# Norm stages of a four-layer vision tower: addition, norm, turn and router product in one unrolled block by groups of four tiles

**Profile.** How to read it: one execution, slowest core, us unless ns; L and a number is a source line. 1 busy time by engine, 2 the same in 40 slices (tenths; PEclk the granted TensorE clock), 3 DMA queues, 4 the chain that set the end, 5 groups by cost and what they waited for, 6 DMA issues and landing times. The chain is left out here.

```text
span 2760.7 us, 45402 instructions
## 1 busy us (share of the span) xinstructions
PE 2111.9 (76%) x13260; PEld 1494.0 (54%) x13260; DVE 1301.2 (47%) x2968; ACT 895.0 (32%) x1852; POOL 729.3 (26%) x728
## 2 busy tenths in 40 slices
PE   9746777884974994977899647776579953999998
PEld 9412224573753883654467312222469843989987
DVE  4349983324554113553112679999522236222222
ACT  1247862222341332332112455554222211221111
POOL 0004540002010452000000027776023421344343
PEclk9658996785885996996899769999689965999999
DMA  7000000000003771000210000000067714777774
GB/s 210 15 0 1 0 0 1 0 0 6 1 0 87 196 205 35 1 0 0 61 58 18 0 0 1 0 0 0 23 199 217 218 30 132 214 220 223 226 202 126
DMA packets 77891, 201.83 MB, mean 73 GB/s; under 512 B 17718, under 2 KB 47289, under 8 KB 69465
## 3 DMA queue, kind: packets, MB, share of 16 engines
q1 hardware_dynamic: 52760, 169.74, 18.7%
q0 software_dynamic: 25056, 31.22, 6.9%
HBM read 179.25 MB, written 22.91 MB: 73 GB/s over the span
## 5 line engine op out<-in xcount | busy, mean ns | idle before, releaser
L1742 POOL DMA_INDIRECT sums<-yblock,put x129 | 206.0, 1597 | 422.5 <-DVE yblock L2005 316.2
L1995 DVE TENSOR_TENSOR hid<-sa,banks 128x512 f32<-128x512 f32 (+1 forms) x183 | 105.9, 579 | 353.1 <-ACT sa L1882 218.4
L1790 PE MATMUL banks<-xTblock,wt 128*128 128x256 f32 (+1 forms) x1464 | 267.9, 340 | 1.9 <-ACT xTblock L1861 1.5
L1815 PE MATMUL banks<-wt,hid 128*128 128x192 f32 x1548 | 268.5, 327 | 0.1
L1882 ACT ACTIVATE sa<-banks 128x512 f32<-128x512 f32 (+1 forms) x183 | 93.2, 509 | 488.2 <-PE banks L1801 449.0
L1815 PEld LDWEIGHTS banks<-wt,hid 128*128 128x128 f32 x1548 | 249.2, 190 | 3.8 <-DVE hid L1995 3.0
L1790 PEld LDWEIGHTS banks<-xTblock,wt 128*128 128x128 f32 x1464 | 235.4, 193 | 24.8 <-issue 1.9
L632 PE MATMUL banks<-g,consts 128*128 128x400 f32 x384 | 184.7, 571 | 60.2 <-DVE g L771 56.2
L740 POOL TENSOR_TENSOR w<-u,spreadB 128x400 f32<-128x400 f32 x192 | 192.9, 1037 | 86.9 <-ACT spreadB L711 86.9
L371 PE MATMUL banks<-consts,xs 100*96 100x100 f32 (+1 forms) x320 | 72.8, 384 | 172.4 <-DVE xs L322 132.9
L1737 POOL DMA_INDIRECT xblock<-table,take x135 | 134.5, 997 | 224.1 <-DVE put L1971 114.2
(11 more groups left out here) (397 smaller groups left out, 3767.8 us busy)
## 6 DMA issues: line engine op xcount, KB each, us to landing
wt<-L3f_packed SPq DMA_DIRECT2D x41, 1152.0 KB, 5.6
wt<-L3f_packed SPq DMA_DIRECT2D x41, 576.0 KB
wt<-L3m_packed SPq DMA_DIRECT2D x20, 1152.0 KB, 5.5
wt<-L_packed SPq DMA_DIRECT2D x20, 579.0 KB
wt<-L3m_packed SPq DMA_DIRECT2D x20, 577.0 KB
wt<-L_packed SPq DMA_DIRECT2D x20, 576.0 KB
pixels<-pixels SPq DMA_DIRECT2D x16, 375.0 KB, 4.0
wu<-L_up SPq DMA_DIRECT2D x8, 576.0 KB, 4.8
```

The source lines that it names most:

```text
L1742: nc.gpsimd.indirect_dma_start(t.sums, bass.IndirectOffsetOnAxis(put[:, q:q + 1], 0), y[:, b % 2, q - column_of_block[b], :], None, comput ...
L1790: nc.tensor.matmul(bank[:, n * j:n * (j + 1)], wt[:, v, cols(base, 2 * p + j)], xT[:, v, 0, 0:n], start=(j == 0), stop=False, skip_group_c ...
L1815: last = nc.tensor.matmul(bankY[s], hid[:, m, 128 * s:128 * (s + 1)], wt[:, v, DOWN_AT + DIM * m:DOWN_AT + DIM * (m + 1)], start=(m == 0 a ...
L1995: nc.vector.tensor_tensor(hid[:, 2 * p:2 * p + 2, 0:n], sa[:, (PAIRS * v + p) % 2, 0:2 * n].rearrange("p (m n) -> p m n", m=2), second[:, ...
```

**Old kernel.**

| | before |
|---|---|
| median of 3 runs | 2768.43 us (2767.41 to 2771.04) |
| span of the profiled execution | 2760.7 us |
| PE busy | 2111.9 us (76%) |
| DVE (VectorE) busy | 1301.2 us (47%) |
| ACT (ScalarE) busy | 895.0 us (32%) |
| POOL (GpSimd) busy | 729.3 us (26%) |

**Computes.**

```python
def _layernorm(x, axis=-1, eps=1e-05):
    m = jnp.mean(x, axis=axis, keepdims=True)
    v = jnp.var(x, axis=axis, keepdims=True)
    return (x - m) / jnp.sqrt(v + eps)
...
h = h + _L0_attn_ref(_layernorm(h), ...)   # state-space mixer
h = h + _L0_ffn_ref(_layernorm(h), ...)    # 8 experts, 1 picked
h = h + _L1_attn_ref(_layernorm(h), ...)   # attention, one head
h = h + _L1_ffn_ref(_layernorm(h), ...)    # norm, 12 heads, norm, 8 experts, 2 picked
h = h + _L2_attn_ref(_layernorm(h), ...)   # 12 heads
h = h + _L2_ffn_ref(_layernorm(h), ...)    # 8 experts with capacity, 2 picked
h = h + _L3_attn_ref(_layernorm(h), ...)   # _rms, state-space mixer, _rms, 8 experts, 2 picked
h = h + _L3_ffn_ref(_layernorm(h), ...)    # 16 experts, 4 picked
...
def _L1_ffn_ref(x, ...):
    h = _layernorm(x, ln1_g, ln1_b)        # a norm of a norm
    ...
    x = x + a
    h2 = _layernorm(x, ln2_g, ln2_b)
    logits = t @ gate_w.T + gate_b         # the router product
...
def _rms(x, g):                            # layer 3, also on top of a norm
    return x * jax.lax.rsqrt(jnp.mean(x * x, axis=-1, keepdims=True) + EPS) * g
```

**Change tried.** Statistics, root, scaling and turning go by groups of four tiles in one unrolled block. `normalise` can take a `source`: then the addition of `add_back` is made in the same block, straight from the stage's output, without the staging copy; and a `gate`: then the router product is made there too. GpSimd scales the tiles in place of VectorE (but for two of the last four). With `second`, the inverse roots of a norm and of the norm of that norm come from one variance; VectorE then scales for turning and GpSimd for keeping. The attention adds its result to `h` on GpSimd inside its loop, where a block of its own did. `route` finds the logits ready in a bank in four of its five calls. Lines of the old functions that are removed are not repeated below.

```diff
+GROUP = 4
+def normalise(t, src, eps, *, source=None, keep=None, second=None, centred=True, gain=None, bias=None, wide=False, gate=None,
+              ones_row=False):
     nc = t.nc
+    DEPTH = 8
+    both = second is not None
+    direct = keep is not None and not both
+    parts = 128 if wide else HALF
     with ExitStack() as st:
...
+        xs = None if direct else t.sbuf("xs", [TILE, DEPTH, LINE if wide else DIM], st)
...
         ident = t.w["ident"]
+        bankA, bankT, bankL = t.bank[0:4], t.bank[4:7], t.bank[7]
+        rows = lambda n: keep[:, n, :] if direct else xs[:, n % DEPTH, :]
+        of = lambda g: slice(GROUP * g, GROUP * (g + 1))
+        whichs = 2 if both else 1
+        last_by_dve = lambda n: not both and n >= TILES - GROUP and n % 2 == 1
+        by_dve = lambda n: sum(last_by_dve(m) for m in range(n + 1))
+        by_pool = lambda n: n + 1 - by_dve(n)
         with t.block() as block:
+            @block.tensor
+            def _(pe):
+                def turn_(n):
+                    if both or last_by_dve(n):
+                        pe.wait_ge(scaled, n + 1 if both else by_dve(n))
+                    else:
+                        pe.wait_ge(kept, by_pool(n))
+                    if n >= 3:
+                        pe.wait_ge(copied, n - 2)
+                    for k in range(2):
+                        last = nc.tensor.transpose(bankT[n % 3][0:parts, TILE * k:TILE * (k + 1)], rows(n)[:, parts * k:parts * (k + 1)],
+                                                   ident[0:TILE, 0:TILE])
+                    last.then_inc(turned, 1)
+                def judge(n):
+                    pe.wait_ge(copied, n + 1)
+                    for k in range(2):
+                        depth = gate[k].shape[0]
+                        experts_ = gate[k].shape[1]
+                        last = nc.tensor.matmul(bankL[0:TILE, experts_ * n:experts_ * (n + 1)], t.xT[0:depth, k, TILE * n:TILE * (n + 1)], gate[k],
+                                                start=(k == 0), stop=(k == 1))
+                    last.then_inc(judged, 1)
+                for g in range(TILES // GROUP + 1):
+                    if source is not None and g < TILES // GROUP:
+                        for n in range(GROUP * g, GROUP * (g + 1)):
+                            if n >= 4:
+                                pe.wait_ge(added, n - 3)
+                            source(n, bankA[n % 4]).then_inc(produced, 1)
+                    if g:
+                        for n in range(GROUP * (g - 1), GROUP * g):
+                            turn_(n)
+                            if gate is not None and n >= 2:
+                                judge(n - 2)
+                if gate is not None:
+                    judge(TILES - 2)
+                    judge(TILES - 1)
             @block.vector
             def _(dve):
+                smalls = 0
+                def one(instruction):
...
+                    smalls += 1
+                    instruction.then_inc(small, 1)
+                    dve.wait_ge(small, smalls)
+                def add(n):
+                    dve.wait_ge(produced, n + 1)
+                    nc.vector.tensor_tensor(src[:, n, :], src[:, n, :], bankA[n % 4][0:TILE, 0:DIM], ALU.add).then_inc(added, 1)
+                def statistics(n):
+                    if source is not None:
+                        dve.wait_ge(added, n + 1)
+                    nc.vector.bn_stats(bn[:, n, :], src[:, n, :]).then_inc(bn_done, 1)
+                def variance(g):
+                    for n in range(GROUP * g, GROUP * (g + 1)):
+                        dve.wait_ge(bn_done, n + 1)
+                        nc.vector.bn_aggr(mv[:, n, :], bn[:, n, :]).then_inc(mv_done, 1)
+                    dve.wait_ge(mv_done, GROUP * (g + 1))
+                    mean, spread = mv[:, of(g), 0], mv[:, of(g), 1]
+                    if centred:
+                        nc.vector.tensor_scalar(shift[:, of(g)], mean, -1.0, None, ALU.mult)
+                        if both:
+                            nc.vector.tensor_scalar(var[:, 0, 1, of(g)], spread, 1.0 + second, eps * second, ALU.mult, ALU.add)
+                        nc.vector.tensor_scalar(var[:, 0, 0, of(g)], spread, eps, None, ALU.add).then_inc(var_done, 1)
+                    else:
+                        one(nc.vector.tensor_tensor(shift[:, of(g)], mean, mean, ALU.mult))
+                        nc.vector.scalar_tensor_tensor(var[:, 0, 0, of(g)], shift[:, of(g)], eps, spread, ALU.add, ALU.add).then_inc(var_done, 1)
+                def invert(g):
+                    dve.wait_ge(root_done, g + 1)
+                    nc.vector.reciprocal(inv[:, 0:whichs, of(g)], var[:, 1, 0:whichs, of(g)]).then_inc(inverted, 1)
+                def scale(n):
+                    if not direct and n >= DEPTH:
+                        dve.wait_ge(turned, n - DEPTH + 1)
+                    at = slice(n, n + 1)
+                    which = 1 if both else 0
+                    if wide:
+                        nc.vector.tensor_scalar(rows(n)[:, DIM:LINE], src[:, n, 128:DIM], shift[:, at], inv[:, which, at], ALU.add, ALU.mult)
+                    if centred:
+                        nc.vector.tensor_scalar(rows(n)[:, 0:DIM], src[:, n, :], shift[:, at], inv[:, which, at], ALU.add, ALU.mult).then_inc(scaled, 1)
+                    else:
+                        nc.vector.tensor_scalar(rows(n), src[:, n, :], inv[:, which, at], None, ALU.mult).then_inc(scaled, 1)
+                def settle(g):
+                    invert(g)
+                    mine = [n for n in range(GROUP * g, GROUP * (g + 1)) if both or last_by_dve(n)]
+                    if mine:
+                        dve.wait_ge(inverted, g + 1)
+                    for n in mine:
+                        scale(n)
+                for g in range(TILES // GROUP):
+                    first = GROUP * g
+                    for n in range(first, first + GROUP):
+                        if source is not None:
+                            add(n)
+                            if n > first:
+                                statistics(n - 1)
+                            if n == first + 1 and g:
+                                settle(g - 1)
                         else:
+                            statistics(n)
+                            if n == first and g:
+                                settle(g - 1)
+                    if source is not None:
+                        statistics(first + GROUP - 1)
+                    variance(g)
+                settle(TILES // GROUP - 1)
+            @block.scalar
+            def _(act):
+                def root(g):
+                    act.wait_ge(var_done, g + 1)
+                    nc.scalar.activation(var[:, 1, 0:whichs, of(g)], var[:, 0, 0:whichs, of(g)], ACT.Sqrt).then_inc(root_done, 1)
+                def take(n):
+                    act.wait_ge(turned, n + 1)
+                    at = slice(TILE * n, TILE * (n + 1))
+                    turned_ = bankT[n % 3][0:parts, 0:2 * TILE].rearrange("p (k n) -> p k n", k=2)
+                    if gain is None:
+                        nc.scalar.activation(t.xT[0:parts, :, at], turned_, ACT.Identity).then_inc(copied, 1)
+                    else:
+                        for k in range(2):
+                            last = nc.scalar.activation(t.xT[0:HALF, k:k + 1, at], turned_[:, k:k + 1, :], ACT.Identity, scale=gain[0:HALF, k:k + 1],
+                                                        bias=bias[0:HALF, k:k + 1] if bias is not None else 0.0)
+                        last.then_inc(copied, 1)
+                nc.scalar.preload_act_table(ACT.Sqrt)
+                root(0)
+                for g in range(TILES // GROUP):
+                    if g + 1 < TILES // GROUP:
+                        root(g + 1)
+                    for n in range(GROUP * g, GROUP * (g + 1)):
+                        take(n)
             @block.gpsimd
             def _(pool):
+                if ones_row:
+                    nc.gpsimd.memset(t.xT[HALF:HALF + 1, :, 0:TOKENS], 1.0).then_inc(ones_done, 1)
+                    pool.wait_ge(ones_done, 1)
+                for n in range(TILES):
+                    if last_by_dve(n):
+                        continue
+                    pool.wait_ge(inverted, n // GROUP + 1)
+                    if not both and not direct and n >= DEPTH:
+                        pool.wait_ge(turned, n - DEPTH + 1)
+                    out = keep[:, n, :] if keep is not None else rows(n)[:, 0:DIM]
+                    at = slice(n, n + 1)
+                    if wide:
+                        nc.gpsimd.tensor_scalar(rows(n)[:, DIM:LINE], src[:, n, 128:DIM], shift[:, at], inv[:, 0, at], ALU.add, ALU.mult)
+                    if centred:
+                        nc.gpsimd.tensor_scalar(out, src[:, n, :], shift[:, at], inv[:, 0, at], ALU.add, ALU.mult).then_inc(kept, 1)
+                    else:
```

(98 more changed lines are left out.)

128 lines of the change are left out of this document (20 added, 108 removed).

**Outcome.** The edit saved 4.2% of the run time.

The kernel went from 2767.92 us (median of 4 runs) to 2654.69 us (2644.01 to 2658.08, 4 runs). The ratio is 0.9584, with a 95% interval of 0.9554 to 0.9614. In a second comparison on one chip it went from 2757.28 to 2649.93 us, ratio 0.9607 (0.9591 to 0.9623). So the change is worth 107 to 113 us.

The account below looks back on a forecast made before the run. In the short stretches between large stages no engine was taken as the limit: steps run one after another. Gains summed to 111 us, less 11 us for GpSimd chains and code fetching: 100 us gained, 2668 us, range 2640 to 2705.

Parts of the forecast that it names:

- deduction: 11 us taken off the 111 us sum, for GpSimd scaling inside each group's chain and for fetching unrolled code.
- three further additions: Add-backs lying before a norm; each pair takes about the longer of the two and a fill, 12 us less each: 36 us.
- single norms: Layer 2's mixer norm gives 3 us; layer 0's mixer norm, with two GpSimd operations per tile, gives nothing.
- second norms: The second norm of a norm disappears as a pass of its own in two places: 32 us.
- The end of layer 3's mixer: Add-back, norm and router product in one block: 46 us becomes about 38, with PE's 35 us of work; 8 us gained.
- Three norms with a router product: Norms without add-back go from about 28 us to about 20, PE's 17 plus the fill: 24 us.
- The addition under the attention and the dropped staging copy: The 3.4 us whole-tensor addition moves under the attention and an add-back loses its staging copies: 8 us.
- GpSimd at 0.5 us a tile: GpSimd's scaling estimated at 0.5 us a tile, 8 us for sixteen, mostly hidden but inside each group's chain.
- The slower outcome: GpSimd scaling costs 1 us or more, groups wait, 10 us given back in each of eleven blocks: 2780 us; slower 0.02.

**Why the prediction was right.**

It said 2668 us, 100 us less, by overlap of steps that stood one behind another in the short blocks between the stages. Measured were 2654.69 us, 113 us less, inside the range. The main cause holds. The eleven short stretches between the large stages went from 368.7 to 255.3 us, 113 us less: the engines' busy times in them add up to 489 us and not 552, and on average 1.9 engines are at work at a time and not 1.5. About 31 us of it are a dropped pass, shown by that change alone on the kernel before. The rest is steps standing beside each other: the kernel gets slower by 21 us with the router products made apart, by 14 us with VectorE scaling, by 12 us with the additions apart and by 15 us with one group of sixteen tiles. What the unrolling of the loops is worth by itself no run shows; in the norm ahead of layer 2's attention, unrolled but in one group of sixteen tiles, 1.2 us of a gain of 5.0 were left.

That the sum came out so near, 111 us before its deduction against 113 us in the stretches, is in part luck. Its parts were sized less well than the whole: three further additions were put at 36 us and gave 23.5, and four other terms gave more than they were given (14 for 8, 29 for 24, and 7.7 for 3 us in the single norms; the second norms 33 for 32).

- *The end of layer 3's mixer, 46 to 38 us, 8 us gained.* It gained 14.1 us. The estimate added PE's old times; PE did the same 192 instructions in 28.3 us, not 34.6, as the granted clock of the stretch was 0.81 in place of 0.66. With the addition or the router product made apart, 5.9 or 6.0 us of the gain are lost, and 5.1 and 3.8 us of these are a longer busy time of PE for the same instructions, at granted clocks of 0.69 and 0.77. So here a shared block paid in large part through quicker PE work.
- *Three norms with a router product, 8 us each.* They gained 8.4, 8.5 and about 12 us. Putting the product into the norm is worth 3.6 us in the first two and 6.6 us in the third. It is less than the product's own 10.8 us because PE then has no gap for sixteen tiles at 0.91 us each; the rest is the norm itself.
- *Three further additions that share a block with the norm, 12 us each.* This is the term whose reason fell, and it was too large: the three gained 8.0, 7.7 and 7.8 us. In layer 0, with the additions back in blocks of their own, the two stretches still took only 22.0 and 20.0 us, against 28.0 and 29.0 before. So 2.0 us of the first gain and nothing of the second come from the shared block. The rest is that of an unrolled addition without staging copy and with four banks (ahead of layer 1's mixer it takes 8.4 us, not 12.8) and of a shorter norm (11.0 us, not 14.9). Where the added product is heavy, ahead of layer 3's mixer, the shared block is worth 3.8 us.
- *The second norm of a norm, 16 us in two places.* Right: with this alone on the old kernel the two stretches fell by 15.2 and 15.8 us. The whole kernel got 25 us faster, as the attention behind ran 5 us longer, its first 60 us at a granted clock of 0.63 and not 0.72.
- *The addition under the attention and the dropped staging copy, 8 us.* 3.7 and 2.7 us. The attention's GpSimd additions cost it 0.8 us at most (132.4 us with them, 131.6 without).
- *The single norms, 3 and 0 us.* 5.0 and 2.6 us. GpSimd's scaling and the groups of four are behind this, and they lean on each other: in the norm ahead of layer 2's attention, which fell from 16.1 to 11.1 us, VectorE's scaling costs 3.3 us and one group of sixteen tiles 3.8, more than 5.0 in sum.
- *GpSimd at 0.5 us a tile.* Right, 521 ns. The engine table of the Trainium skill's page "Trainium Architecture — The Big Picture" (section "The five engines, in one table") lists streaming elementwise work under what GpSimd is not for, as it is half as fast as VectorE. The trace agrees that it is slower, but by less: VectorE took 383 ns for the same tile before. It still was the better place, since VectorE has the additions and statistics of the same tiles to do: with VectorE scaling everywhere the kernel took 14 us more.
- *11 us off for GpSimd inside each group's chain and for fetching unrolled code.* The chain was seen rightly: a group ahead of layer 1's mixer takes 5.55 us, in which VectorE is idle for 2.07 us at the end. Its price lies within the stretches' times, which gained 113 us with it, so no deduction from 111 was needed for it. That it was there to be removed is shown by two changes of order, products two groups ahead and the root after two copies, which make the kernel faster again, to 2628.82 us. Code fetching was not tested by itself. What did take back 9 us was something that the sum did not have: the large stages behind the blocks got longer, layer 2's attention by 6.5 us (4.3 in a second profile of the same kernel), with its first 60 us at a granted clock of 0.68 in place of 0.78. That the 11 us taken off come near these 9 us is luck.

The slower outcome, 2780 us, would have needed a GpSimd scaling of 1 us a tile; it took half of that.

What stays open is why the clock comes up earlier or later in that attention. Its first 60 us were granted 0.78, 0.74, 0.68 and 0.53 in different kernels, with PE busy for 45 to 48 us of them each time. Additional transposes in the norm ahead of it raised the granted clock at the norm's end to 0.80, but PE then did 0.17 us of work in 6 us early in the attention and was back at 0.50; the kernel's ratio stayed at 0.9607.

**What to carry to other kernels.**

Before fusing two blocks, run each by itself unrolled, without a staging copy and with as many banks as are free. Most of what looks like the gain of fusion may be had that way, and with a light product the fused block can be slower than the two. In a fused block that goes by groups, follow one group around, from its first addition to the next one's. Any step that an engine takes for the next group ahead of work that others wait for in this one, as the root here, can lengthen the ring for all. And read the granted clock beside each stretch: a part of what looks like saved waiting can be the same PE work at a higher clock.

The page "Perfetto Trace Analysis" of the Trainium skill (section "Optimization Strategy") advises interleaving regimes and looking for gaps and what releases them; the trace agrees in part. A gap of 2.07 us on VectorE and one of 0.55 us on PE ahead of a group's last turn led to two changes of order worth 22 us, but the block in which they were found gained 1.2 us at best; most came where the product is heavier, ahead of layer 3's mixer.

**What the hardware showed that was not expected.**

- The same stage of the same code, layer 2's attention, took 150.5 to 163.2 us in different kernels. Its first 60 us were granted 0.78 at the one end and 0.53 at the other, and the clock stayed at its higher level only after some 30 and 56 us. This is as much as the differences between some versions. Two profiles of one and the same kernel also gave 204.0 and 199.4 us for layer 1's experts. So small gains are better read in their own stretch than in the total: two stretches that were 1.2 and 1.3 us shorter did not show in a median.
- PE was busy for 47.6 of 60 us and was granted 0.53 all the same.
- Alternating between a turn and an 8-row product, PE was busy for 5.00 of 5.00 us at a granted clock of 0.50, while its weight loads stood idle for 0.26 and 0.48 us at each switch. A tile took 1.39 us, so four of them cost as much as waiting a whole group's chain of 5.55 us.
- VectorE's scaling of a tile took 375 ns while GpSimd was not at work, and 500 ns in the same kernel where GpSimd was scaling beside it.
